# Later weight loads and the zeroing of the routing scratch issued in portions during self-attention

**Profile.** How to read it: one execution, slowest core, us unless ns; L and a number is a source line. 1 busy time by engine, 2 the same in 40 slices (tenths; PEclk the granted TensorE clock), 3 DMA queues, 4 the chain that set the end, 5 groups by cost and what they waited for, 6 DMA issues and landing times.

```text
span 413.5 us, 12973 instructions
## 1 busy us (share of the span) xinstructions
PE 392.5 (95%) x5102; PEld 295.8 (72%) x5103; DVE 251.4 (61%) x729; ACT 207.1 (50%) x605; POOL 51.1 (12%) x80
## 2 busy tenths in 40 slices
PE   8989999999999999999999999999999999899992
PEld 7867878778786766666766676666564576889991
DVE  1376767856765876666767676767763832244453
ACT  1063444442716467767667666767673104335530
POOL 4010001101010101000010101010100072213333
PEclk9999999999999999999999999999999999999998
DMA  8998200000000014051313322900000022112211
GB/s 256 377 377 272 53 3 3 2 4 2 4 3 3 4 39 153 2 191 53 141 63 129 108 86 89 403 9 2 2 2 2 1 90 76 65 51 73 67 42 35
DMA packets 15255, 34.48 MB, mean 83 GB/s; under 512 B 2381, under 2 KB 9150, under 8 KB 13920
## 3 DMA queue, kind: packets, MB, share of 16 engines
q1 hardware_dynamic: 13952, 30.72, 21.0%
q0 software_dynamic: 1104, 2.76, 1.9%
q10 hardware_dynamic: 144, 0.23, 0.2%
HBM read 27.27 MB, written 6.70 MB: 82 GB/s over the span
## 4 chain that ended last, share of the span: by engine, by line
PE 79%; DVE 8%; issue 4%; ACT 4%; DMA 1%; POOL 1%; POOLq 0%; SPq 0%; DVEq 0%; another core or an unknown queue 0%; ACTq 0%
PE banks L461 11%; PE banks L672 10%; PE banks L652 6%; PE banks L849 5%; PE banks L689 5%; PE banks L567 5%; PE banks L538 4%; PE banks L560 4%; PE banks L483 4%; PE banks L920 4%; PE banks L941 3%; ACT p L1001 3%; PE banks L930 3%; PE banks L503 3%; PE banks L525 3%
## 5 line engine op out<-in xcount | busy, mean ns | idle before, releaser
L1320 DVE CUSTOM_DVE_ANT_0 p<-banks,mask 112x375 f32<-112x375 f32 x128 | 62.9, 545 | 25.2 <-PE banks L652 25.1
L1057 ACT ACTIVATE p<-p,nm 112x375 f32<-112x375 f32 x128 | 74.0, 603 | 2.3 <-DVE nm L1320 2.2
L1064 ACT ACTIVATE pT<-banks 128x336 f32<-128x336 f32 x96 | 42.4, 442 | 41.5 <-PE banks L672 41.2
L1001 ACT ACTIVATE p<-banks,nm 128x112 f32<-128x112 f32 x128 | 43.3, 364 | 31.9 <-DVE nm L1177 31.9
L672 PEld LDWEIGHTS banks<-ident,p 112*128 112x128 f32 (+1 forms) x384 | 38.7, 139 | 26.6 <-issue 18.4
L672 PE MATMUL banks<-ident,p 112*128 112x112 f32 (+1 forms) x384 | 52.2, 266 | 1.0 <-DVE nm L1320 0.6
L461 PE MATMUL banks<-x2T,arena 128*128 128x224 f32 x256 | 51.6, 357 | 0.0
L461 PEld LDWEIGHTS banks<-x2T,arena 128*128 128x128 f32 x256 | 47.6, 190 | 1.7 <-issue 0.5
L374 POOL TENSOR_TENSOR rstd<-veps,minus_half 128x1 f32<-128x1 f32 x14 | 7.7, 549 | 274.1 <-DVE veps L1209 274.1
L1170 DVE TENSOR_SCALAR arena<-banks 128x448 f32<-128x448 f32 x32 | 19.6, 617 | 22.8 <-PE banks L461 22.8
L652 PE MATMUL banks<-kT,qz 32*112 32x375 f32 x256 | 28.8, 516 | 1.8 <-DVE x2T L1352 1.1
(11 more groups left out here) (150 smaller groups left out, 589.7 us busy)
## 6 DMA issues: line engine op xcount, KB each, us to landing
arena<-in_ug SPq DMA_DIRECT2D x8, 1024.0 KB, 5.4
arena<-in_dn SPq DMA_DIRECT2D x8, 512.0 KB, 6.4
mid<-in_ctxT SPq DMA_DIRECT2D x8, 375.0 KB, 3.0
slots_s<-blank SPq DMA_DIRECT2D x14, 128.5 KB, 3.5
arena<-in_wqk SPq DMA_DIRECT2D x7, 256.0 KB, 5.5
slots_x<-blank SPq DMA_DIRECT2D x14, 128.0 KB, 7.5
p<-slots_s SPq DMA_DIRECT2D x9, 128.5 KB, 2.1
kT<-slots_x SPq DMA_DIRECT2D x9, 128.0 KB
```

Of the source, the lines that this page charges most:

```text
L1001: e = act.activation(p1[g][:, i], PE_S1[g % 2][:, i * 128:i * 128 + S], ACT.Exp, bias=nm1[:, n:n + 1], accum_out=rs1[:, n:n + 1])
L1057: act.activation(p2[i % RING], p2[i % RING], ACT.Exp, bias=nm2[:, i % H:i % H + 1], scale=-1.0).then_inc(exp2, 1)
L1064: act.activation(pT2[:, i % RING], PE_T2[r][:, 0:KT * S].rearrange("p (k n) -> p k n", k=KT), ACT.Copy).then_inc(pt2_act, 1)
L1320: v.tensor_tensor_reduce(p2[i % RING], PE_S2[r][0:S, 0:S2], bias[:], 1.0, 3e38, ALU.add, ALU.min, accum_out=nm2[:, i % H:i % H + 1]).then_ ...
```

**Old kernel.**

| | us |
|---|---|
| median of 3 runs | 415.36 (414.71 to 415.54) |
| the profiled execution's own time | 415.26 |
| its span in the trace | 413.5 |
| TensorE busy | 392.5 (95%) |
| VectorE busy | 251.4 (61%) |
| ScalarE busy | 207.1 (50%) |
| GpSimd busy | 51.1 (12%) |

**Task.**

```python
x = _layernorm(x + attn(x, w_qkv, w_out, b_out))            # 16 heads of 64
x = _layernorm(x + xattn(x, ctx_1024, mask, Wq, bq, Wk, bk, Wv, bv, Wo, bo))   # 16 heads of 16

def ffn(x_):                                                # 896 rows
    idx = jnp.argmax(x_ @ router.T, axis=-1)                # one of 8 experts
    h = _silu(x_ @ gate[e].T) * (x_ @ up[e].T)              # for every expert e, 512 wide
    y = (h @ down[e].T) of the chosen expert
    ys = _silu(x_ @ w_gate_s.T) * (x_ @ w_up_s.T) @ w_down_s.T
    return y + ys

out = _layernorm(x + ffn(x))
```

**Change tried.** SyncE now waits on the score semaphores before each portion of the later transfers. The order among them changes in one place: the output weights `wout` and the rows `xres` move behind the small loads and the mask. No other engine's program is changed.

```diff
             sp.dma_start(xT[:, 1:], a["xT"][:, 1:]).then_inc(xT_loaded[1], 16)
-            sp.dma_start(wout, a["wout"]).then_inc(w_loaded["out"], 16)
-            sp.dma_start(xres[:], a["x"]).then_inc(w_loaded["x"], 16)
+            sp.wait_ge(scores1[0], 1)
             for j, n in enumerate(("b_out", "bv", "bo")):
                 sp.dma_start(rows[:, j, :], a[n].to_broadcast([128, C])).then_inc(w_loaded["small"], 16)
             sp.dma_start(mask_i[:], a["mask"]).then_inc(w_loaded["mask"], 16)
             sp.dma_start(cols[:, 0, :], a["bq"]).then_inc(w_loaded["small"], 16)
             sp.dma_start(cols[:, 1, :], a["bk"]).then_inc(w_loaded["small"], 16)
             sp.dma_start(routerT[:], a["router"]).then_inc(w_loaded["small"], 16)
+            sp.wait_ge(scores1[0], 2)
+            sp.dma_start(wout, a["wout"]).then_inc(w_loaded["out"], 16)
+            sp.wait_ge(scores1[2], 2)
+            sp.dma_start(xres[:], a["x"]).then_inc(w_loaded["x"], 16)
             for j, n in enumerate(("wq", "wk", "wv", "wo")):
                 sp.dma_start(wx[:, j], a[n]).then_inc(w_loaded["small"], 16)
+            sp.wait_ge(scores1[0], 4)
             for p in range(2):
                 sp.dma_start(ctxT[:, p], a["ctxT"][p]).then_inc(ctx_loaded[p], 16)
+            sp.wait_ge(scores1[0], 5)
             sp.dma_start(ugs[:], a["ug"][E]).then_inc(w_loaded["shared"], 16)
             sp.dma_start(dns[:], a["dn"][E]).then_inc(w_loaded["shared"], 16)
 
             sp.wait_ge(consts, 3)
+            sp.wait_ge(scores1[0], 6)
             for t in range(ROUTED_TILES):
                 sp.dma_start(slots_x[t * TILE:(t + 1) * TILE, :], blank[:, 0:C]).then_inc(zeroed, 16)
+            sp.wait_ge(scores1[0], 7)
             for t in range(ROUTED_TILES):
                 sp.dma_start(slots_s[t * TILE:(t + 1) * TILE, :], blank[:]).then_inc(zeroed, 16)
```

**After the run.** Change in run time: -0.47%.

The changed kernel takes 413.45 us (median of 22 runs), and the kernel before 415.15 us (median of 22 runs beside them). The ratio is 0.9953, with a 95% interval of 0.9942 to 0.9965, so the change saves 1.95 us (1.45 to 2.41 us, each as one minus the ratio, times 415.15 us; the two medians differ by 1.70 us). The range of the prediction held the time; the gain is nearly twice the 1.0 us that it forecast.

A forecast was written before the change was run, and what follows sets the result against it. The prediction took TensorE to set the pace in self-attention. From 415.36 us it took 1.44 us for a removed stop and gave 0.4 back, about 1.0 us off: 414.4 us, range 413.2 to 416.0.

The forecast's parts named there:

- The reading of the stop: Within one group of self-attention value products, TensorE's 1.44 us stop, released by "issue", was instructions late behind bulk transfers.
- The sum: Over the whole kernel: 1.44 us removed, less 0.4 us given back, about 1.0 us off 415.36 us.
- The 1.44 us: TensorE's stop within one group of value products, claimed to go once the queue is empty before batch 0's scores.
- The 0.4 us: Batches 1 to 6: a short stop or two of the same kind from the later bursts, 0.4 us in all.
- The way to the other side: Bursts in batches 1 to 6 each delay a fetch about one stop; two make 416.8 us; slower given 0.18.
- The lack of new waits: Nothing new awaited: mask issued at 21.6 us, used at 36.2; wout issued in batch 1, used at 55.5.

**Why the gain was nearly twice the forecast.**

**The main cause.** The kernel before lost 1.69 us because TensorE ran out of instructions: its second 16 KB packet of instructions started at 28.86 us instead of about 22.6, behind the loads of later weights, and TensorE stood between its 344th and 345th matmul until 1.45 us after the packet's end. With the later loads in portions, the packet started at 22.86 us, the stop was gone, and TensorE was 1.69 us further on, relative to where it stood before that place; it still was, to within 0.1 us, when the routed tiles began, over 310 us later. The measured gain is 1.95 us, 1.45 to 2.41, which holds the 1.69. Where the later transfers met a fetch again, the stop came back: with all of them behind one wait, at 40.3 us and 1.64 us long (414.69 us in all); with 3.4 MB put into batch 1 at once, at 45.1 us and 1.05 us long (414.43 us), against 415.17 us before and 413.45 us with the change. The ratios of these two, 0.9988 (0.9972 to 1.0004) and 0.9984 (0.9966 to 1.0002), lie above the 0.9953 (0.9942 to 0.9965) of the change and can't be told from the kernel before.

The Trainium skill, page "Runtime: NRT & Kernel Launch", section "Instruction fetch mechanics", says that an engine's instruction memory is refilled in blocks of 16 KiB, 256 instructions, by a DMA queue of its own while the block before is executed. The traces agree: 39 packets of 0.64 MB in all, and stops that lie 510, 254 and 252 instructions apart, near two blocks, one and one. The same section calls the cost of crossing a block mostly hidden; here one crossing was not, with 1.69 us, and the measurement decides.

**The reading of the stop: right.** The prediction took an idle time of TensorE with the releaser "issue", in a stretch with the transfers at a share of about 1.0, for instructions that came late. The packets of the instruction queue show it. Only zeroing the scratch late left the stop in place (1.42 us; ratio 0.9985, 0.9969 to 1.0002), and only changing the order of the loads did too (1.69 us; ratio 1.0001, 0.9979 to 1.0022). What is left is the holding back of the weights, alone or together with these two; it was not run alone.

**The step that failed: the sum, in both of its terms.** The prediction took 1.44 us off, and gave 0.4 back.

- The 1.44 us was the idle column of the timeline. From start to start the stop cost 1.69 us: 2.75 us for the group of 64 value products with it, and 1.06 without. The idle column begins at the modelled end of the last matmul, and so leaves out a part of what the stop takes.
- The 0.4 us stood for a short stop or two in the bursts of batches 1 to 6; no row gave it its size. The cost was 0.0: TensorE was 1.23 us ahead of the kernel before at 31 us and 1.24 us ahead at the first routed tile. One short stop did come. The changed kernel's fifth packet of instructions started at 41.17 us, after the transfer of `wout` and before that of `xres` and `wx`, and was not held up. The sixth started 2.5 us late behind `xres` and `wx`, and TensorE stood for 0.24 us before its 853rd matmul, until 1.56 us after that packet's end. But right behind that place the kernel before waits 0.31 us for VectorE, and the changed kernel no longer did, so the stop took up a wait that was there anyway.

With the two terms put right the sum is 1.69 us, within the 1.45 to 2.41 that were measured.

**The way to the other side: a real mechanism, escaped in part by luck.** The prediction gave as the strongest way to a slower kernel that each later burst holds up a fetch, for a time of 416.8 us. A burst of 3.4 MB in batch 1 did so, for a stop of 1.05 us. In the changed kernel one fetch was held up by 2.5 us and missed its need by only 0.24 us, at a place where TensorE would have waited anyway. The prediction did not place the portions by the fetches, so that they pass so well is luck of this split.

**The lack of new waits: right.** The mask was used at 34.97 us (36.20 before) and `wout` at 54.30 (55.53). GpSimd waited longer for the loads (44.1 us in place of 20.6), which held TensorE up nowhere: from 32 to 140 us all its waits are for VectorE and ScalarE, 0.5 us at most.

**What the profiles show beyond that.** The two profiled spans differ by 2.9 us, more than the 1.95 us of the comparison, and the profiled execution of the changed kernel was a quick one: 412.32 us, 1.13 us below the median of its 22 runs, where that of the kernel before took 415.26 us, 0.11 above its median. 1.7 us of the difference comes late, mostly from a wait of TensorE for a tile of `slots_x`: 1.5 us in the profile of the kernel before, none in that of the changed one. It is left out of the explanation: added to the 1.69 us it would make 3.4 us, beyond the 2.41 us of the interval.

The traces show what goes with this wait: TensorE's last packet of instructions, the 39th. In the kernel before it ran from 359.94 to 361.27 us, while the tile was being loaded. Of the tile's 144 packets of data 135 had ended by 360.88 us; the other nine started at 361.25 us, as the packet of instructions ended. So 15 of the tile's 16 parts had landed by 361.23 us, the last one at 362.64 us, and TensorE went on at 362.69 us. With only the zeroing late it was the same: the 39th packet ran to 362.25 us, 15 parts had landed by 362.59 us and the last at 363.55 us, for a wait of 1.2 us. In the other four traces the 39th packet started 0.96 to 2.3 us after the tile had landed, and the wait was 0.3 us or less. That the late part shared a DMA engine with the packet is inferred from these times. What places this packet, and how often it falls so before and after the change, stays open, as there is one profile for each kernel.

**What to carry to other kernels.**

Before bulk loads are issued "all at once, as early as possible", look at the queue of instructions: where an engine issues hundreds of short instructions in a few microseconds while the data queue is full, as TensorE did here, its next block of instructions can come late, and it stands with "issue" as the releaser (the view's word where it finds nothing that the engine waited for). Hold back what is needed only later, in portions, and keep them clear of the places where the engine changes blocks; holding everything behind a single wait only moves the stop. To price such a stop, compare the starts of the same instructions with and without it, not the idle column, and look whether a wait that was there anyway takes it up.

**What had not been expected of the hardware.**

A single 16 KB packet was delayed by 6.2 us (from the 218th matmul at 22.62 us to the packet's start at 28.86) while the data queue moved 2.61 MB in 6.4 us; in the changed kernel, with the data queue nearly empty, the same packet took 0.96 us and started with the 218th matmul (both at 22.86 us), and with all later loads behind one wait it did so too (23.60 and 23.58). The Trainium skill, page "DMA: Bandwidth & Descriptors", section "Queues, rings and completion order", says that a DMA engine takes turns between its queues, a whole packet of descriptors at a time. A turn of several descriptors ahead of the fetch would fit a delay, but no run here shows the turns. And TensorE started again 1.3 to 1.6 us after the packet's end in all six stops. The effect also runs the other way: where a packet of instructions ran while a 128 KB tile was loaded, one sixteenth of the tile landed 1.4 us after the rest (361.23 and 362.64 us), and TensorE waited 1.5 us for it.
